# A graph network's attention loop with four unread identity products ahead of each sum and of each half batch of look-ups

## What was changed

A function `keep_busy` sends a number of bfloat16 products of 128 x 128 by 128 x 248 to TensorE. Their operands are the bits of the float32 identity, read as bfloat16; they write the last 248 columns of a bank, which the program reads nowhere. Four of them go ahead of each half batch of look-ups, into bank 3, and four ahead of each sum, into the sum's bank. The sum's wait for the add four before it is moved ahead of these, and thereby ahead of its waits for one-hot squares and messages.

```diff
+            filler = ident32[:, :].bitcast(BF16)
+
+            def keep_busy(to, times):
+
+                for _ in range(times):
+                    nc.tensor.matmul(bank[to][:, 2 * P + H:4 * P], filler[:, 0:P], filler[:, 0:2 * P - H], start=True, stop=True)
+
             def look_up(n, q):
                 if q == 0:
                     pe.wait_ge(ohT_ready, n + 1)
                     pe.wait_ge(look_copied, n)
+                keep_busy(3, 4)
                 blks = load_blocks(mybir.EngineType.PE, 0, n * 16 + q * HALF)
...
             def aggregate(n, r, u):
+                pe.wait_ge(added, 16 * n + u + 1)
+                keep_busy(4 + u % 4, 4)
                 if u % HALF == 0:
                     pe.wait_ge(oh1_ready, 2 * n + u // HALF + 1)
                 if u % 4 == 0:
                     pe.wait_ge(message_ready, 4 * n + u // 4 + 1)
-                pe.wait_ge(added, 16 * n + u + 1)
                 nc.tensor.matmul(bank[4 + u % 4][:, 0:DH], oh[:, u, :], ring[r][:, u, :], start=True, stop=True).then_inc(summed, 1)
```

## The computation

```python
h = jnp.maximum(_layernorm(x), 0.0)
x = x + first_layer(h, src, dst, edge_type_16)      # relation matrices, forward and backward
h = jnp.maximum(_layernorm(x), 0.0)
h = (h @ W).reshape(N, 8, 32)
a_src = jnp.einsum('nhf,hf->nh', h, att_src)
a_dst = jnp.einsum('nhf,hf->nh', h, att_dst)
e = leaky_relu(a_src[src] + a_dst[dst], 0.2)
e_exp = jnp.exp(e - segment_max(e, dst, N)[dst])
alpha = e_exp / segment_sum(e_exp, dst, N)[dst]
out = segment_sum(alpha[:, :, None] * h[src], dst, N)
x = x + out.reshape(N, 256) + bias
```

## The kernel as it stood

| | before |
|---|---|
| median of 3 runs | 4727.4 us (4705.15 to 4732.7) |
| the profiled execution | 4735.99 us, span 4734.1 us |
| TensorE products busy | 3885.9 us (82%) |
| VectorE busy | 2602.9 us (55%) |
| GpSimd busy | 2635.0 us (56%) |
| ScalarE busy | 1284.9 us (27%) |
| mean granted TensorE clock | 0.761 |

### One profiled run, no edit

One profiled execution on the slowest core, in us unless ns is written; L12 is line 12 of the kernel. 1 busy time (PEld: TensorE's weight loads), 2 busy tenths in 40 slices (PEclk: granted clock), 3 DMA queues, 4 the chain that ended last, 5 costly groups with the idle time before them and its releaser, 6 DMA issues.

```text
span 4734.1 us, 56414 instructions
## 1 busy us (share of the span) xinstructions
PE 3885.9 (82%) x11150; PEld 2207.9 (47%) x11151; DVE 2602.9 (55%) x5561; ACT 1284.9 (27%) x2543; POOL 2635.0 (56%) x2774
## 2 busy tenths in 40 slices
PE   6899899899999999888888888865777777777772
PEld 2444444455555555433333333334555555555551
DVE  7668674244444444444444444464666666666667
ACT  2553333222222222100000000013444444444441
POOL 1000000477777777777777777724766666666650
PEclk9999999999999999755555555566666666666666
DMA  6233233566666666633333333334333333333352
GB/s 192 111 139 143 109 133 147 193 204 204 206 204 205 205 204 206 140 96 96 96 96 97 98 97 97 97 58 125 112 108 108 104 107 105 104 99 107 106 95 73
DMA packets 244655, 618.61 MB, mean 131 GB/s; under 512 B 55061, under 2 KB 107433, under 8 KB 244514
## 3 DMA queue, kind: packets, MB, share of 16 engines
q0 software_dynamic: 119808, 330.72, 27.1%
q1 hardware_dynamic: 124706, 286.52, 16.8%
HBM read 388.98 MB, written 228.06 MB: 130 GB/s over the span
## 4 chain that ended last, share of the span: by engine, by line
PE 51%; issue 14%; POOL 14%; DVE 13%; DVEq 3%; DMA 3%; SPq 1%; ACT 1%; POOLq 0%; ACTq 0%
PE bank L825 15%; POOL arena L523 13%; PE bank L918 11%; PE bank L772 9%; PE bank L834 8%; PE bank L880 5%; DVE arena L1046 2%; DMA arena<-table,idxst 2%; DVEq L368 2%; DVE arena L1047 2%; DVE arena L1385 1%; PE bank L781 1%; DVE wreg L1325 0%; PE bank L762 0%; PE bank L904 0%
## 5 line engine op out<-in xcount | busy, mean ns | idle before, releaser
L523 POOL DMA_INDIRECT arena<-table,idxst x1664 | 1702.0, 1023 | 480.8 <-issue 408.2
L834 PE MATMUL bank<-arena 128*128 128x257 f32 x3328 | 1379.5, 532 | 233.0 <-DMA arena<-table,idxst 149.5
L834 PEld LDWEIGHTS bank<-arena 128*128 128x128 f32 x3328 | 723.0, 246 | 991.8 <-issue 469.7
L825 PE MATMUL bank<-wreg,hT 128*128 128x512 f32 x1568 | 742.3, 596 | 9.8 <-ACT hT L637 9.8
L772 PE MATMUL bank<-wreg,hT 128*128 128x512 f32 x1568 | 704.0, 602 | 18.1 <-ACT wreg L584 17.6
L1241 DVE TENSOR_TENSOR arena<-arena,bank 128x257 f32 x832 | 352.1, 423 | 643.0 <-PE bank L834 583.1
L1241 DVE TENSOR_TENSOR wreg<-wreg,bank 128x257 f32 x832 | 352.0, 423 | 577.1 <-PE bank L834 531.4
L1385 DVE TENSOR_TENSOR arena<-arena,bank 128x264 f32 x832 | 356.1, 428 | 267.8 <-PE bank L918 183.4
L511 POOL COPY idxst<-sidx 128x8 int32<-128x8 int32 x2 | 0.4, 196 | 869.4 <-DMA table<-wreg 869.4
L772 PEld LDWEIGHTS bank<-wreg,hT 128*128 128x128 f32 x1568 | 299.5, 194 | 356.8 <-issue 353.2
L643 ACT COPY wreg<-bank 128x512 f32<-128x512 f32 x392 | 229.9, 587 | 792.7 <-PE bank L825 792.7
(11 more groups left out here) (190 smaller groups left out, 3504.8 us busy)
## 6 DMA issues: line engine op xcount, KB each, us to landing
table<-wreg SPq DMA_DIRECT2D x392, 512.0 KB, 2.9
arena<-table,idxst POOLq DMA_INDIRECT x1664, 2.9
wreg<-locd SPq DMA_DIRECT2D x52, 512.0 KB, 3.8
hTd<-hT SPq DMA_DIRECT2D x49, 128.0 KB, 2.6
xin<-hTd SPq DMA_DIRECT2D x49, 128.0 KB, 3.0
out<-xr SPq DMA_DIRECT2D x6, 1024.0 KB
xr<-in_x SPq DMA_DIRECT2D x6, 896.0 KB, 11.1
wreg<-segd SPq DMA_DIRECT2D x52, 96.5 KB
```

The lines of the kernel that those rows point to most:

```text
L523: pool.indirect_dma_start(to(slot), None, from_table, bass.IndirectOffsetOnAxis(idxst[:, j, u:u + 1], 0)).then_inc(gathered[slot], 16)
L825: mm = nc.tensor.matmul(bank[g % 2][:, :], hT[:, 0, c, :], wrel[:, 2 * g:2 * g + 2, c, :], start=(c == 0), stop=(c == 1))
L834: nc.tensor.matmul(bank[4 + u % 4][:, 0:DA], oh[:, u, :], rows[:, u, 0:DA], start=True, stop=True).then_inc(agg_done, 1)
```

## A guess before measuring

The prediction took a round of TensorE and VectorE to bound each of 52 batches, TensorE almost wholly at low clock. It added 25 us for unhidden fillers and 40 for half-rate work: 4727 + 65 = 4792 us, between 4680 and 4980.

## Measured

The edit cost 0.94% of the run time.

| | before | after |
|---|---|---|
| median (5 runs each, same chip; the 3 of before above are among them) | 4720.29 us (4705.15 to 4732.7) | 4765.41 us (4758.73 to 4773.48) |
| ratio, 95% interval | | 1.0094 [1.0068, 1.012] |
| the profiled execution | 4735.99 us, span 4734.1 | 4758.73 us, span 4756.9 |
| mean granted TensorE clock | 0.761 | 0.839 |

What follows compares the result with a forecast made beforehand.

Steps and rivals of the forecast that it cites:

- slower by over 1%: Whole kernel: the outcome class given the highest chance, 0.52, against 0.26 for within 1% and 0.22 for faster by over 1%.
- The clock would rise to nearly full: Attention loop: fillers bring gain only by keeping TensorE's clock up, with a tenth of the work still at half rate.
- A filler takes 0.12 us: TensorE at full clock: estimated 0.12 us per filler, 0.48 for four, 0.96 per sum with fillers, 2.4 per half batch of look-ups.
- TensorE's sums and look-ups would go from 19 us per batch to 20.2: Attention loop: present mix some 19 us, 20.2 with fillers at full clock, so about 1.2 us more per batch.
- Waits hide part of the fillers: Message waits and look-up register loads: they hide part of the 1.2 us per batch, leaving about 0.5, 25 us in all.
- A tenth of the work at half rate would cost 40 us: Attention loop: waits let the clock fall now and then, adding 0.8 us per batch, 40 us.
- the total of 65 us: Whole kernel: the predicted addition to 4727 us, from 25 us of unhidden filler cost and 40 us of work at half rate.
- The other side: Full clock, fillers at 0.10 us or less mostly vanishing in waits: 25.3 us per batch, 4665 us; faster by over 1%: 0.22.

## Review

### Why the prediction was nearly right, and which step was not

Predicted were 4792 us, between 4680 and 4980, with slower by over 1% as the likeliest case. Measured were 4765.41 us, 0.94% [0.68, 1.20] above before: the direction and the range hold, the likeliest class is missed narrowly.

The main cause of the slowdown: fillers in front of every sum and half batch of look-ups make an undisturbed batch of the attention loop longer, from 23.6 to 26.1 us (those in which VectorE's loop turns around from 27.0 to 29.4), and the full clock that they keep can only save the batches that ran at half, which is less. An undisturbed batch is one whose burst, the ten sums and all look-ups that run back to back, had the full clock already but for, at most, its first sums. The growth lies in the burst part (10.66 to 13.04 us by the chain of waits); the rest of the batch, which VectorE sets, takes 12.92 and 13.06, and 12.95 in a batch that ran nearly all at half clock. By batches: undisturbed ones alone would have averaged (2 x 23.57 + 26.97) / 3 = 24.7 us before; the mean was 26.59, so all that the low clock cost was at most 1.9 us per batch, 96 us over 51. After, the mean is 27.23, 2.5 us above the 24.7: a price of 129 us against a gain of 96. The difference, 33 us, is the growth of the loop in the two traces (1356.0 to 1388.5 us).

Point by point:

- *The clock would rise to nearly full.* Right: from 0.65 to 0.91 in the loop. Moving the wait alone left it at 0.66, so the fillers did it.
- *A filler takes 0.12 us, four 0.48, a sum with fillers 0.96, half a batch of look-ups 2.4.* A little high: 0.105, 0.42, 0.87 and 2.11. The estimate from the look-ups' records was close.
- *TensorE's sums and look-ups would go from 19 us per batch to 20.2, and the 1.2 us more would be paid, less 0.7 hidden in waits.* This step failed. With the measured prices those sums and look-ups come to 16 x 0.87 + 2 x 2.11 = 18.1 us, less than 19, and by this sum the kernel should have become faster by 0.9 us per batch or more. It did not, because much of the 19 us was time at half clock that cost nothing, and part of the fillers fell into waits. Taken apart, the sum has the clock give back 7.5 us per batch (19 to 11.5) and the fillers take 8.7 (11.5 to 20.2); the runs showed at most 1.9 and about 2.5. With 40 fillers put only where TensorE waits, a batch at full clock throughout took 23.63 us; batches of before with a mean clock of 0.72 and 0.85 took 23.57. Outside the burst the chain is VectorE's, and in the burst a register load of 1.92 us on TensorE takes the place of what the first sums gain: moving the two loads of a batch into waits took 0.5 us off the undisturbed batch. The clock counts in the burst alone, and mainly in batches whose bursts run at half (28.9 us).
- *Waits hide part of the fillers.* Right, and more of them than was taken: of 7.6 us of fillers per batch, 2.5 us show in an undisturbed batch, net of what the full clock takes off the first three sums (2.64 to 1.35 us). The share depends on the number: 0.8 of 3.8 us with half as many fillers, 7.7 of 15.1 with twice as many.
- *A tenth of the work at half rate would cost 40 us.* Of the right kind: 0.91 is not 1.00, and about half of the time at half rate is in the turnaround batches (0.88 over 29.4 us, against 0.94 over 26.1 in the other two of three). But by the prediction's own sums a tenth at half rate would add 1.9 us per batch (a tenth of 39 less 20.2), not 0.8. What it cost was not measured by itself. That the total of 65 us came near the 45 measured is luck: gain and price were both put three to four times too high, and their difference was left nearly right.
- *The other side: fillers that vanish in waits at full clock, 25.3 us per batch.* With 40 fillers in the waits alone an undisturbed batch paid nothing, but the kernel was 0.33% [0.14, 0.51] slower, not faster: the clock then fell in the bursts of the long batches (0.50 there, 0.85 in the loop's mean), and those of 28.7 us stayed. Half as many fillers at every place made the kernel 0.5% [0.3, 0.7] slower, with 32.2 us in ten of the fifteen batches of the loop's turnaround.

### What to carry to other kernels

Before paying for a higher clock, compare single iterations at a low and at a high granted clock: if some with half of their time at the low level are as short as any, only the rest can gain, and their excess over the short ones is the ceiling of the gain (here 96 us, less than the fillers' price). Price a filler by the undisturbed iteration with and without it, not by its time in the chain of waits: what stands in the chain replaces waits that would have stood there instead. A mean granted clock says little; read it in the bursts that are on the path, and read from the chain of waits which engine holds the rest.

### What the runs showed of the hardware

- TensorE busy without a gap, as the trace records it, did not bring the full clock: 13.0 us at 0.50 in the kernel before (3725 to 3738 us), and a whole batch of 28.9 us at 0.52 with TensorE busy for 24.1. The Trainium skill (page "TensorE: Matmul & The Clock Gate", section "Part 1: The HAM clock gate", table of the states) has the full clock follow on sustained work; these rows do not agree, and the measurement decides. Bursts that included four or eight fillers at each place kept it: 0.93 to 1.00 over their undisturbed batches.
- Reading eight registers on TensorE took 1.92 us, 0.24 each, and the look-ups behind it started only after its end (1.17 us of idle time at full clock); on VectorE the same read took 1.83 us. The Trainium skill (page "Runtime: NRT & Kernel Launch", section "Instruction fetch mechanics") says about 200 ns per register for such loads from HBM at the start of a kernel; here the source is on-chip memory, and the price is much the same.
- The turn of the loop costs 3.4 us every three batches (26.97 against 23.57 us). It is VectorE's loop that holds the chain there, 2.84 us between the two records of its branch, while TensorE waits for it. With four fillers at each place the clock fell to 0.50 behind that wait (3856.6 to 3862.6 us).
